# Straight code for the middle halves, and scatters of list entries paced by weight products, in a two-layer AdaLN and mixture-of-experts kernel

## The chip, the cores and the metric

The kernel runs on one core of a Trainium2 chip. The metric is the time of one execution on the device in microseconds (us). Five engines take part: TensorE (PE, matrix products), VectorE (DVE), ScalarE (ACT), GpSimd (POOL) and SyncE (SP, which only issues DMA transfers here). Each runs its own list of instructions and meets the others by semaphores; DMA transfers are issued from the lists of SP, ACT and POOL.

## The reference

Two layers work on x, 4 sequences of 1024 tokens with 1024 channels. Each layer first gates its input with a bidirectional scan (`_bi_wkv`), then runs a feed-forward part, and adds the result to x. The scan part takes k and v from a side input and decays per channel; it gives `base = sigmoid(x) * num / den`. The feed-forward part of layer 0 is one dense product. That of layer 1 is a shared expert and 32 routed ones, four for each token:

```python
def _L1_ffn_ref(x, norm_w, router_w, w1, w2, sg, su, sd):
    h = _rmsnorm(x, norm_w)
    flat = h.reshape(-1, H)
    scores = jax.nn.softmax(flat @ router_w.T, axis=-1)
    topk_w, topk_ids = lax.top_k(scores, K)
    topk_w = topk_w / jnp.sum(topk_w, axis=-1, keepdims=True)
    ...
    gu = lax.ragged_dot(xs, w1, group_sizes)
    ys = lax.ragged_dot(silu(g) * u, w2, group_sizes)
    ...
    shared = jax.nn.silu(flat @ sg) * (flat @ su) @ sd
    return residual + (routed + shared).reshape(B, S, H)

x = x + _L0_ffn_ref(_L0_cond_ref(x, ...), ...)
x = x + _L1_ffn_ref(_L1_cond_ref(x, ...), ...)
```

## The kernel before

**Stages.** The 4096 tokens are cut into 8 *halves* of 512. The scans work on 32 *blocks* of 128 channels by 1024 tokens; one block is a *unit* of work for DVE and ACT, with a clip on POOL. In the first stage eight units run alone while PE, ACT and SP split the shared weights into a high and a low part. Then, in half 0 to half 5, four units run interleaved with the 32 *steps* of a half. Halves 6 and 7 have no units left; DVE also does the routing there. Behind half 7 PE makes eight closing products, and then the loop over the experts follows, which takes the larger part of the time.

**A half.** PE makes one *weight product* at a step: 24 matmuls of 128 by 512 (L1385), with the weight piece streamed from DRAM by SP. Steps 0 to 15 hold eight products of layer 0's dense weight and eight products of the shared expert's last weight for the half before; steps 16 to 31 the 16 gate and up products of the shared expert. Half 0 has no half before it, so it makes 24 products, the others 32, and the eight that are still owed for half 7 are the closing products. Each raises the semaphore `product` by one. Between the products PE takes sums of squares for the norm (L1395), turns the finished output tiles by token (L1421), turns the normed tiles and makes the router's logits (L1405, L1407), and turns the logits (L1414).

**Loops.** PE has a loop of its own over the halves 1 to 5 (`with pe.Fori(1, HALVES - 2) as h`, L1493). SP, ACT and DVE share the frame `with_halves`, whose lines 323 to 326 hold their loop over the same halves, four units and 32 steps in each turn. In it the half is a register, and so are the addresses and the semaphore values that depend on it. Half 0 and the halves 6 and 7 are written out.

**The list.** Routing gives each token four places in a list of slots in DRAM, `slots_dram`. DVE places the choices of the first 28 tiles of 128 tokens (`EARLY`) near the end of half 6 and raises `entry_ready` to 1, and those of the last four tiles in half 7 and raises it to 2. POOL then writes the entries with indirect DMAs (`put_entries`, L541), four to a tile, 128 in all; four semaphores `put_out` count them in turn. Behind these stand in POOL's list: the wait for all scatters, the load of the whole list into SBUF (L573), and the gather of the first 128 rows that an expert needs (`gather_rows`, L515 to L521). PE turns each gathered tile (`transpose_x`, L1454), the first of them ahead of the last closing product:

```python
for o in range(CB):
    if o == CB - 1:
        transpose_x(0)
    product(HALVES, o - CB, ahi_s, alo_s, "a_lo_s" if o == 0 else None, (HALVES - 1) * CB)
    if o:
        out_by_token(HALVES - 1, o - 1)
out_by_token(HALVES - 1, CB - 1)
```

The second gather waits until PE has turned the first tile; ACT (L807) and DVE (L1300) split the turned rows into a high and a low part, and DVE adds the last closing product to the residual (`down`, L1198) behind that. Then the loop over the experts begins on PE (L1521).

Of the kernel before, what the change touches and what calls it, by code (L numbers as in the profile page):

```python
# [15 lines left out]
HALVES = TOK // HALF  # L16
# [3 lines left out]
STEPS = FILLS_PER_UNIT * UNITS_PER_HALF  # L20
# [69 lines left out]
def adaln_moe(nc, x_t, side_t, cond, w_all, u_all, lin_sb, norm_w, router_t, shared_w, expert_w, out):  # L90
# [12 lines left out]
    with ctx:  # L103
# [96 lines left out]
        s = {}  # L200
# [26 lines left out]
        def apart(eng):  # L227


            eng.sem_inc(s["apart"], 1)  # L230
# [74 lines left out]
        def with_halves(eng, unit, fill, tail, alone, weights=lambda: None):  # L305


            with eng.Fori(0, UNITS_PER_HALF - 1) as v:
                for par in range(2):
                    unit(2 * v + par, par, lambda i: alone(2 * v + par, i))  # L310
            last = 2 * UNITS_PER_HALF - 1
            unit(last - 1, 0, lambda i: alone(last - 1, i))

            def last_alone(i):
                fill(-1, STEPS - FILLS_PER_UNIT + i, first=False, prev=False, next_=True)
                alone(last, i)
                if i == FILLS_PER_UNIT - 1:
                    weights()

            unit(last, 1, last_alone)  # L320
            for q in range(UNITS_PER_HALF):
                unit(2 * UNITS_PER_HALF + q, q % 2, lambda i: fill(0, q * FILLS_PER_UNIT + i, first=True, prev=False, next_=True))
            with eng.Fori(1, HALVES - 2) as h:
                for q in range(UNITS_PER_HALF):
                    unit(h * UNITS_PER_HALF + (2 * UNITS_PER_HALF + q), q % 2,
                         lambda i: fill(h, q * FILLS_PER_UNIT + i, first=False, prev=True, next_=True))
            for h in range(HALVES - 2, HALVES):
                for i in range(STEPS):
                    fill(h, i, first=False, prev=True, next_=h < HALVES - 1)
            tail()  # L330
# [3 lines left out]
        def _(sp):  # L334
# [137 lines left out]
            for m in range(4):  # L472
                load_raw(0, m)
            with_halves(sp, unit, fill, tail, alone, weights)

            def load_weights(j):
# [11 lines left out]
        def _(pool):  # L488
# [45 lines left out]
            def put_entries(t):  # L534

                par = t % PUTS
                if t >= PUTS:
                    pool.wait_ge(put_sem[par], t // PUTS * (16 * TOPK))
                for k in range(TOPK):
                    apart(pool)  # L540
                    pool.indirect_dma_start(slots_dram[:, :],  # L541
                                            bass.IndirectOffsetOnAxis(where[:, t * TOPK + k:t * TOPK + k + 1].bitcast(u32), 0),
                                            entry[:, 2 * (t * TOPK + k):2 * (t * TOPK + k) + 2], None).then_inc(put_sem[par], 16)
# [19 lines left out]
            pool.wait_ge(s["fill_out"], 16)  # L563
            pool.wait_ge(s["entry_ready"], 1)
            for t in range(EARLY):
                put_entries(t)
            pool.wait_ge(s["entry_ready"], 2)
            for t in range(EARLY, TT):
# [26 lines left out]
        def _(sc):  # L595
# [225 lines left out]

            side_exp(0)
            with_halves(sc, unit, fill, tail, alone)

            def split_weights(j, q, g):
# [52 lines left out]
        def _(ve):  # L878
# [422 lines left out]

            ve.wait_ge(s["masks"], 9)
            with_halves(ve, unit, fill, tail, lambda u, i: None)

            def split_weights(j, q):
# [309 lines left out]
```

## Time and profile before

| | us |
|---|---|
| median of three runs | 4749.93 (4746.29 to 4753.65) |
| the profiled execution | 4746.82, span 4745.1 |
| PE busy | 4414.4 (93%) |
| DVE busy | 2589.6 (55%) |
| ACT busy | 1795.9 (38%) |
| POOL busy | 716.9 (15%) |
| weight products L1385 on PE, x6144 matmuls | 1453.8 |
| expert products L1521 and L1535 on PE | 1700.9 and 834.9 |

The shares are means over stages with different limits. The halves lie between about 344 and 2055 us of the span, the experts behind them. The page's line of 40 slices shows DVE at 80% and more up to the 14th slice, and at 10 to 50% from there on, while PE is at 90% and more from the fifth slice to the last but one. In the page's chain of the work that ended last, PE has 75%, DVE 13%, ACT 4%, "issue" (time in which the engine waited for nothing that the profile shows) 6%.

A busy PE is not PE at its peak: its clock is granted at one of two levels, and the granted clock of a stretch (1.00 is 2.4 GHz, 0.50 is 1.2 GHz) stands in the windows' own column.

### The profile page before, as it was taken

Reading aid. Unit: us, or ns where it says so; the run is one execution under the profiler, and the core shown is the slowest. Engines: PE = TensorE matmul, PEld = TensorE weight load, DVE = VectorE, ACT = ScalarE, POOL = GpSimd, SP = SyncE. Lnnn points to the kernel's source line nnn. Section 1 sums busy time; section 2 is a strip of 40 time slices with the busy share of each in tenths; the row PEclk is TensorE's granted clock in tenths of the full one; section 3 lists DMA queues with packets and bytes.
Section 4 is the critical chain, followed back from the end, with each engine's and each line's share of the span. In section 5 each row is a group of like instructions: output and inputs, shape, how many; then the busy total and the mean of one; then the engine's idle time right before and its main releaser. Section 6 shows DMA issues by size and latency. Waiting matters only on the chain.

```text
span 4745.1 us, 62332 instructions
## 1 busy us (share of the span) xinstructions
PE 4414.4 (93%) x19732; PEld 3524.3 (74%) x19735; DVE 2589.6 (55%) x2781; ACT 1795.9 (38%) x2596; POOL 716.9 (15%) x934
## 2 busy tenths in 40 slices
PE   4446999999999999999999999999999999999998
PEld 1124877777677877778888887888888878888787
DVE  8889999999999853433143333443432143333432
ACT  5555555555555422232132323333331142222331
POOL 1010000000000007311111111111111111111111
PEclk7778999999999999999999999999999999999999
DMA  5564767676676757664354544555553264444533
GB/s 209 212 227 171 274 248 270 229 271 238 219 277 242 277 191 234 208 219 111 62 164 111 150 133 141 183 157 155 179 148 80 57 197 130 110 115 112 162 106 62
DMA packets 247946, 835.20 MB, mean 176 GB/s; under 512 B 28160, under 2 KB 61056, under 8 KB 222976
## 3 DMA queue, kind: packets, MB, share of 16 engines
q1 hardware_dynamic: 172944, 572.77, 33.9%
q0 software_dynamic: 47728, 160.07, 15.7%
q10 hardware_dynamic: 27136, 100.67, 5.7%
q8 instruction: 68, 1.11, 0.1%
q14 instruction: 70, 0.57, 0.0%
HBM read 652.40 MB, written 181.01 MB: 176 GB/s over the span
## 4 chain that ended last, share of the span: by engine, by line
PE 75%; DVE 13%; issue 6%; ACT 4%; DMA 2%; DVEq 0%; ACTq 0%; SPq 0%; POOL 0%; POOLq 0%
PE ps L1521 35%; PE ps L1535 17%; PE ps L1385 16%; PE ps L1454 3%; DVE work L931 1%; PE ps L1510 1%; DVE work L925 1%; DVE work L948 1%; DMA out<-work 1%; DVE work L950 1%; DVE work L928 1%; DVE work L939 1%; PE ps L1407 1%; DVE work L952 1%; DVE work L936 1%
## 5 line engine op out<-in xcount | busy, mean ns | idle before, releaser
L1521 PE MATMUL ps<-halves 128*128 128x512 f32 x7152 | 1700.9, 394 | 25.6 <-DVE halves L1296 22.1
L1521 PEld LDWEIGHTS ps<-halves 128*128 128x128 f32 x7152 | 1339.8, 189 | 303.8 <-DVE halves L1296 24.3
L1385 PE MATMUL ps<-halves 128*128 128x512 f32 x6144 | 1453.8, 396 | 29.3 <-issue 29.3
L1385 PEld LDWEIGHTS ps<-halves 128*128 128x128 f32 x6144 | 1157.3, 189 | 302.8 <-issue 64.4
L1535 PE MATMUL ps<-halves 128*128 128x512 f32 x3576 | 834.9, 389 | 1.3 <-DVE halves L1316 1.3
L1535 PEld LDWEIGHTS ps<-halves 128*128 128x128 f32 x3576 | 671.1, 188 | 140.9 <-DVE halves L1316 1.6
L1300 DVE TENSOR_TENSOR halves<-ps,halves 128x1024 fp32r<-128x1024 f32 x150 | 183.7, 1224 | 881.2 <-ACT halves L807 881.2
L1296 DVE TENSOR_TENSOR halves<-work,halves 128x1024 fp32r<-128x1024 f32 (+1 forms) x320 | 440.7, 1433 | 116.1 <-ACT halves L811 116.1
L807 ACT ACTIVATE halves<-ps 128x1024 fp32r<-128x1024 f32 x150 | 154.0, 1027 | 849.6 <-PE ps L1521 849.6
L811 ACT ACTIVATE halves<-work 128x1024 fp32r<-128x1024 f32 (+1 forms) x320 | 369.7, 1221 | 97.0 <-PE ps L1535 66.5
L1316 DVE TENSOR_TENSOR halves<-ps,halves 128x256 fp32r<-128x256 f32 x298 | 112.1, 418 | 485.7 <-ACT halves L839 485.5
L550 POOL TENSOR_SCALAR work<-work 128x1024 f32<-128x1024 f32 x33 | 116.0, 3516 | 1460.9 <-DMA work<-side_t 1460.9
L839 ACT ACTIVATE halves<-ps 128x256 fp32r<-128x256 f32 x298 | 98.7, 383 | 546.6 <-PE ps L1510 546.6
L528 POOL COPY add_idx<-acc 128x1 int32 x149 | 27.2, 183 | 1616.4 <-DVE work L1322 1616.4
L1322 DVE TENSOR_SCALAR work<-ps,acc 128x512 f32<-128x512 f32 x149 | 111.5, 748 | 282.7 <-PE ps L1535 276.1
L531 POOL DMA_INDIRECT out<-work,add_idx x149 | 236.3, 1586 | 131.0 <-POOL add_idx L528 125.3
L1365 PE MATMUL ps<-plain,ident 128*128 128x512 f32 x128 | 89.1, 786 | 177.0 <-ACT halves L690 177.0
L845 ACT ACTIVATE work<-ps,acc 128x512 f32<-128x512 f32 x149 | 101.5, 681 | 395.6 <-PE ps L1535 388.4
L1365 PEld LDWEIGHTS ps<-plain,ident 128*128 128x128 f32 x128 | 30.4, 253 | 220.9 <-ACT halves L690 189.1
L521 POOL DMA_INDIRECT work<-rows_dram,row_idx x151 | 152.6, 1011 | 129.0 <-POOL row_idx L517 122.8
L1454 PE MATMUL ps<-ident,work 128*128 128x128 f32 x1200 | 155.5, 273 | 0.0
L931 DVE TENSOR_TENSOR_SCAN work<-decay,edge_in,work 128x1024 f32<-128x1024 f32 x64 | 153.2, 2394 | 1.1 <-ACT edge_in L635 1.1
(181 smaller groups left out, 3832.5 us busy)
## 6 DMA issues: line engine op xcount, KB each, us to landing
halves<-split_dram SPq DMA_DIRECT2D x512, 512.0 KB, 5.5
work<-expert_w SPq DMA_DIRECT2D x192, 1024.0 KB, 5.4
split_dram<-halves ACTq DMA_DIRECT2D x32, 1024.0 KB, 5.9
plain<-shared_w SPq DMA_DIRECT2D x32, 512.0 KB, 3.9
gated_dram<-work ACTq DMA_DIRECT2D x32, 512.0 KB, 3.7
work<-side_t ACTq DMA_DIRECT2D x32, 512.0 KB, 5.8
work<-x_t ACTq DMA_DIRECT2D x32, 512.0 KB, 5.2
ratio_dram<-work ACTq DMA_DIRECT2D x32, 512.0 KB, 3.1
```

The costliest lines, as they stand in the source:

```text
L521: pool.indirect_dma_start(hx, None, rows_dram[:, :], bass.IndirectOffsetOnAxis(row_idx[:, :].bitcast(u32), 0)).then_inc(s["rows_in"], 16)
L531: pool.indirect_dma_start(out[:, :], bass.IndirectOffsetOnAxis(add_idx[:, :].bitcast(u32), 0), y, None, compute_op=ALU.add).then_inc(s["y_ ...
L807: sc.activation(xhi, ps_xt[:, :], ACT.Copy).then_inc(s["x_hi"], 1)
L811: sc.activation(whi[q][:, part], staged(q, part), ACT.Copy).then_inc(s["w_hi"], 1)
L931: ve.tensor_tensor_scan(F[:, ::-1], d, F[:, ::-1], edge_in[:, 0:1], ALU.mult, ALU.add).then_inc(s["h_bwd"], 1)
L1296: ve.tensor_tensor(wlo[q][:, part], staged(q, part), whi[q][:, part].bitcast(f32), ALU.subtract).then_inc(s["w_lo"], 1)
L1300: ve.tensor_tensor(xlo, ps_xt[:, :], xhi.bitcast(f32), ALU.subtract).then_inc(s["x_lo"], 1)
L1365: pe.matmul(ps[m % 2][:, part], ident[:, :], raw_w[m][:, part], start=True, stop=False)
L1385: last = pe.matmul(bank(k % 4), w, op[:, part], start=(c == 0 and w is w_hi and op is hi), stop=(c == CB - 1 and w is w_lo))
L1454: last = pe.transpose(ps_xt[:, c * P:(c + 1) * P], hx[:, c * P:(c + 1) * P], ident[:, :])
L1521: last = pe.matmul(ps_h[:, a * 512:a * 512 + 512], xp[:, xk * P:(xk + 1) * P], wp[:, rhs], start=(xk == 0 and xp is xhi and wp is whi[q]), ...
L1535: last = pe.matmul(ps_y[:, h * 512:h * 512 + 512], ap_[:, (q * 2 + k) * P:(q * 2 + k + 1) * P], wp[:, rhs:rhs + 512], start=(q == 0 and k ...
```

## The change

The loop over the halves 1 to 5 of SP, ACT and DVE becomes a Python loop, so that its body stands five times in their lists, with constants for registers. PE's loop stays. And POOL waits, ahead of the four scatters of each early tile t, until 223 + t weight products are done; `HALVES` is 8 and `STEPS` is 32.

```diff
@@ -320,7 +320,7 @@
-            with eng.Fori(1, HALVES - 2) as h:
+            for h in range(1, HALVES - 2):
                 for q in range(UNITS_PER_HALF):
                     unit(h * UNITS_PER_HALF + (2 * UNITS_PER_HALF + q), q % 2,
                          lambda i: fill(h, q * FILLS_PER_UNIT + i, first=False, prev=True, next_=True))
@@ -563,6 +563,7 @@
             pool.wait_ge(s["entry_ready"], 1)
             for t in range(EARLY):
+                pool.wait_ge(s["product"], (HALVES - 1) * STEPS + t - 1)
                 put_entries(t)
             pool.wait_ge(s["entry_ready"], 2)
             for t in range(EARLY, TT):
```

The first scatters in POOL's list, as a difference (L541 is one indirect DMA; the brackets name the semaphores waited for; `put_out0` to `put_out3` are the four that count finished scatters):

```order
-L541 DMA slots_dram<-acc 131072x2 [waits entry_ready,ramp,fill_out]
-L541 DMA slots_dram<-acc 131072x2 x15
-L541 DMA slots_dram<-acc 131072x2 [waits put_out0]
+L541 DMA slots_dram<-acc 131072x2 [waits product,entry_ready,ramp,fill_out]
 L541 DMA slots_dram<-acc 131072x2 x3
-L541 DMA slots_dram<-acc 131072x2 [waits put_out1]
+L541 DMA slots_dram<-acc 131072x2 [waits product]
 L541 DMA slots_dram<-acc 131072x2 x3
```

The 16 scatters that stood in one row fall into groups of four, each behind a wait for `product`.

Where the early tiles end and the last four begin, in POOL's list of the kernel after, up to the first gather of rows (`work<-slots_dram` is the load of the list, L521 the gather):

```order
L541 DMA slots_dram<-acc 131072x2 [waits product,put_out3]
L541 DMA slots_dram<-acc 131072x2 x3
L541 DMA slots_dram<-acc 131072x2 [waits entry_ready,put_out0]
L541 DMA slots_dram<-acc 131072x2 x3
L541 DMA slots_dram<-acc 131072x2 [waits put_out1]
...
L574 DMA work<-slots_dram 128x2048 [waits put_out3,put_out2,res,put_out1,put_out0]
L515 TENSOR_LOAD work [waits cols_set,slots_in,z_out,zero_out]
...
L521 DMA work<-rows_dram,row_idx 128x1024 [waits listed_in,row_idx_set]
```

The last four tiles, the load and the gather keep their order; the tile ahead of them now waits for product 250.

At the end of a turn DVE's list before reads (L948 to L952 close a unit, L1168 is the first work of the next half):

```order
L948 SCALAR_TENSOR_TENSOR work<-work,low 128x1024
L950 SCALAR_TENSOR_TENSOR work<-work 128x1024
L952 SCALAR_TENSOR_TENSOR work<-work,neg_gain 128x1024
L323 REGISTER_ALU
L323 COMPARE_AND_BRANCH
L1168 TENSOR_TENSOR work<-ps,work 128x512
```

and after, with lines one lower:

```order
L949 SCALAR_TENSOR_TENSOR work<-work,low 128x1024
L951 SCALAR_TENSOR_TENSOR work<-work 128x1024
L953 SCALAR_TENSOR_TENSOR work<-work,neg_gain 128x1024
L1169 TENSOR_TENSOR work<-ps,work 128x512
L1175 TENSOR_TENSOR work<-ps,work 128x512
```

The branch is gone, and the order of the work is the same. SP and ACT change in the same way.

## Rows read from the trace of the kernel before

**Rows 1.** Windows of halves 3, 6, 7: length, busy us (instructions), clock, DMA.

```profile
core 0: us, PE busy (x) PEld busy (x) DVE busy (x) ACT busy (x) POOL busy (x), PEclk, DMA share, GB/s
958.30:1170.20 211.90, 203.63 (x869) 157.52 (x868) 194.92 (x174) 115.23 (x164) 14.53 (x4) 0.98 0.70 248
...
1591.20:1796.00 204.80, 199.21 (x871) 155.37 (x872) 114.79 (x176) 62.76 (x102) 10.38 (x12) 1.00 0.68 229
1796.00:2002.00 206.00, 200.03 (x875) 155.65 (x874) 72.56 (x150) 56.91 (x92) 121.47 (x123) 1.00 0.70 213
```

**Rows 2.** Timeline, PE, first and fourth turn: start, us, work [idle before].

```profile
750.92 1.41 PE L1385 MATMUL ps<-halves 128*128 128x512 f32 x5 [3.48 <-issue]
...
1383.46 1.80 PE L1385 MATMUL ps<-halves 128*128 128x512 f32 x4 [2.72 <-issue]
```

**Rows 3.** Chain of waits up to PE's restart at the second turn: start, us, work.

```profile
958.74 0.69 DVE halves L1189
959.44 1.81 issue
961.25 18.78 PE ps L1385 x69
```

**Rows 4.** Timeline, DVE, its first work behind its second turn.

```profile
966.84 0.69 DVE L1168 TENSOR_TENSOR work<-ps,work 128x512 f32<-128x512 f32 x1 [3.64 <-issue]
```

**Rows 5.** Timeline, PE, logits by token and first sums of squares, halves 0 to 4.

```profile
459.96 0.60 PE L1414 MATMUL ps<-ident,work 128*128 128x128 f32 x4
...
574.69 1.02 PE L1395 MATMUL ps<-work,ones 128*128 128x512 f32 x2
...
664.73 0.60 PE L1414 MATMUL ps<-ident,work 128*128 128x128 f32 x4
...
785.32 1.02 PE L1395 MATMUL ps<-work,ones 128*128 128x512 f32 x2
...
875.79 0.60 PE L1414 MATMUL ps<-ident,work 128*128 128x128 f32 x4
...
1087.60 0.60 PE L1414 MATMUL ps<-ident,work 128*128 128x128 f32 x4
...
1205.87 1.02 PE L1395 MATMUL ps<-work,ones 128*128 128x512 f32 x2
...
1298.03 0.60 PE L1414 MATMUL ps<-ident,work 128*128 128x128 f32 x4
```

**Rows 6.** Timeline, POOL, the last scatters, list load and first gather.

```profile
1960.78 0.97 POOL L541 DMA_INDIRECT slots_dram<-acc  x1 [2.10 <-issue]
...
1978.62 0.97 POOL L541 DMA_INDIRECT slots_dram<-acc  x1 [0.30 <-issue]
1983.48 0.60 POOL L573 DMA_DIRECT2D work<-slots_dram  x1 [3.89 <-DMA slots_dram<-acc]
...
1992.67 1.02 POOL L521 DMA_INDIRECT work<-rows_dram,row_idx  x1 [0.86 <-POOL row_idx L517]
```

**Rows 7.** Timeline, PE, from the second closing product to the experts.

```profile
2012.92 0.60 PE L1421 MATMUL ps<-ident,work 128*128 128x128 f32 x4
...
2042.96 1.04 PE L1454 MATMUL ps<-ident,work 128*128 128x128 f32 x8
2043.75 5.71 PE L1385 MATMUL ps<-halves 128*128 128x512 f32 x24
...
2053.35 1.12 PE L1421 MATMUL ps<-ident,work 128*128 128x128 f32 x4 [3.46 <-DVE work L1198]
2055.20 7.77 PE L1521 MATMUL ps<-halves 128*128 128x512 f32 x24 [0.73 <-issue]
```

**Rows 8.** The gathers of line L521, all 151: issue to landing.

```profile
DMA to landing us min/median/max: 3.9/4.5/9.2
```

**Rows 9.** DMA issues: work, count, KB each, median us to landing.

```profile
slots_dram<-plain POOLq DMA_DIRECT2D x1, 1024.0 KB, 4.9
work<-slots_dram POOLq DMA_DIRECT2D x1, 1024.0 KB, 6.9
```

**Rows 10.** Windows, the stretch between the halves and the experts; columns as above.

```profile
2050.00:2060.00 10.00, 5.91 (x16) 4.54 (x17) 1.82 (x2) 3.77 (x4) 0.00 (x0) 0.66 0.68 236
```

## The prediction

> **What bounds the kernel now.** Read first the windows, one for each half of 512 tokens [rows 1]. In half 3 TensorE (PE) is busy 203.6 of 211.9 us and VectorE (DVE) 194.9. In half 7, the last, PE is busy 200.0 of 206.0 us although POOL runs nearly all of the 128 scatters there (123 instructions), and in half 6, almost without scatters, 199.2 of 204.8. So PE sets the pace, in steps of one weight product (24 matmuls, 5.7 us), and its idle time under the scatters is 6.0 us against 5.6: they cost it next to nothing where they stand. Any cost of this change has to show as a new wait of PE, any gain as an old one that goes.
>
> Next read PE's restart at the turns of its loop over the halves 1 to 5. PE idles 3.48 us at the first turn and 2.72 us at the fourth [rows 2]; nothing that the profile shows releases it ("issue"). Then the chain that led to the second turn [rows 3]: DVE's last subtraction for the new half (L1189) ends at 959.4, and PE goes on only at 961.25. DVE itself idles 3.64 us at its own turn, until 966.84 [rows 4].
>
> Then compare halves with and without a turn, by two marks of PE in each: the first sum of squares (L1395, two in a row) and the logits by token (L1414) [rows 5]. From the mark L1414 to the next L1395 it takes 114.73 us into half 1, where no loop has turned yet, 120.59 into half 2 and 118.27 into half 4. So a turn costs PE 3.5 to 5.9 us. From L1395 to L1414 inside a half it takes 90.04 us in half 1, 90.47 in half 2 and 92.16 in half 4: a half behind a turn is 0.4 to 2.1 us longer in its second part.
>
> Last read the end of the halves. POOL's last scatter starts at 1978.62, the load of the whole slot list at 1983.48, the first gather of rows at 1992.67 [rows 6]; gathers land 4.5 us after issue in the median [rows 8], so these rows lie ready at about 1997. PE wants them at 2042.96, when it turns them (L1454) ahead of the last of the eight closing products [rows 7]. **That slack of 45.8 us is what the change spends.**
>
> **The change part by part: the scatters.** The 28 early tiles (4 scatters each) no longer run in one piece. Tile t waits for 223 + t weight products. Half 0 makes 24, the halves 1 to 7 make 32 each, so half 7 ends with number 248, and tile 27 waits for number 250, the second of the eight closing products. On PE that product ends at 2012.92, where the first transpose behind it starts [rows 7]. Tile 26 was let go one product (5.7 us) earlier and needs 4 x 1.27 = 5.1 us, so POOL is free by then. The pitch is (1978.62 - 1960.78) / 14 = 1.27 us [rows 6].
>
> Behind that wait stand in POOL's queue: tile 27's 4 scatters, the 16 scatters of the last four tiles (they run from about 1960 today [rows 6], and are now held back too), the wait for all scatters, the load of the slot list, the first gather. The way is serial:
> - product 250 ends 2012.9; from a semaphore to the start of an indirect DMA on POOL 0.86 (the idle time ahead of the gather [rows 6]): 2013.8
> - 19 pitches to the start of the 20th scatter, 24.2: 2038.0
> - from the last scatter's start to the load of the list 4.86: 2042.8
> - from there to the first gather 9.19: 2052.0
> - until its rows land 4.5: 2056.5
>
> PE comes to L1454 at 2042.96 as before, since nothing ahead of it changes, and waits **13.6 us**. What follows L1454 hangs on it in the same order: the split of these rows on ACT and DVE, the last product, the second gather (POOL waits for the transpose), the first product of the experts. So all of it moves by this amount. If PE got to the tail earlier, product 250 would come earlier by the same, and the wait would stay.
>
> Ends for this term: the load of the list takes 6.9 us, and a transfer of the same size to the same tensor 4.9 [rows 9]; the engines carry little at that time, so 2.0 less is possible. The fastest gather landed in 3.9, the slowest in 9.2 [rows 8]. Without the 0.86 too, the lower end is 13.6 - 2.0 - 0.6 - 0.9 = 10.1 us, the upper 13.6 + 4.7 = 18.3. I take 13.6: it copies the rows of the same instructions.
>
> **The clock behind the wait.** In 2050 to 2060, where PE idles for 3.46 and 0.73 us, the mean granted clock is 0.66, so a part of the stretch ran at the lower level, 1.2 instead of 2.4 GHz [rows 10]; the product that starts there takes 7.77 us against 5.71 of the one before [rows 7]. A wait of 13.6 us should do the same to the closing product: + 2.1 us. Nothing, if the clock is back by then; 4.2, if a second product is hit that isn't hit today. I take 2.1.
>
> **Straight code on SP, ACT and DVE.** Their loop over halves 1 to 5 goes; PE keeps its own (L1493, one line lower after). What goes are four turns on each of three engines and the register arithmetic of addresses and waits. A turn costs DVE 3.64 us [rows 4], four 14.6, but that lies beside PE's own turn: DVE had finished what PE needs before PE restarted [rows 3], and half 1, entered without any turn, shows how a half runs when nobody comes late. The cover is PE's own turn: were it gone too, DVE's would be next. So I cost the 3.5 to 5.9 us of PE's turn as staying, and count as gain what a half behind a turn takes longer in its second part: 4 x 0.4 = 1.7 us up to 4 x 2.1 = 8.5, and nothing if those were the clock. I take **- 1.7**, since half 2 is the ordinary half and half 4 the odd one. More code to fetch: halves 6 and 7 are straight code today and PE is busy 97% in them [rows 1], so 0.
>
> The Trainium skill ("Runtime: NRT & Kernel Launch", Instruction fetch mechanics) says that a taken branch whose target isn't at hand makes the engine fetch before it goes on, and that kernels therefore like to be unrolled. The 3.64 us of DVE agree that a turn stalls the engine that takes it; if all four of DVE's turns were on the path the sum would be 14.6 us lower, about zero instead of 14.
>
> **Scatters out of the middle.** At most the 6.0 - 5.6 = 0.4 us of idle PE comes back [rows 1]; I take 0.
>
> **Sum.** 13.6 + 2.1 - 1.7 = 14.0 us. The profiled execution took 4746.8 us (span 4745.1), so 4760.8 by it; it lies 3.1 us under the median of the three runs, 4749.9, so 4763.9 by the median, which is what I forecast: **4764 us**. The ends give 10.1 + 0 - 8.5 = + 1.6 and 18.3 + 4.2 - 0 = + 22.5 us: 4752 to 4772.
>
> **The rivals.**
> - *Not slower: the turns come back.* PE's slow restart would be due to the late SP, ACT and DVE, not to its own branch, and straight code would save the whole 3.5 to 5.9 us at each of four turns, 14 to 23 us. Then 14 + 2 = 16 minus 16 to 25 gives 0 to - 9: 4741 to 4750, say 4746. For it: DVE's turn lies within ten microseconds of PE's [rows 3, 4]. Against it: PE has its own branch there, and restarts 1.8 us after DVE is done [rows 3]. It decides if PE's gap at the turn falls under about 1 us. Chance 0.10. By the rule that the Trainium skill gives on branches, in the place named above, this is the case to expect; PE's own branch, which stays, is a branch by that rule too.
> - *The wait is given back by the experts.* Behind L1454 PE waits 3.46 and 0.73 us today [rows 7]; if those waits were for weights that are loaded and split while PE stands still, they would go: 14.0 - 4.2 - 2.1 (the slow product at 2055.20) = + 7.7, so 4758, within 0.2%. Against it: the 3.46 us wait is for L1198, which DVE runs behind the split of the very rows that come late. Chance 0.12.
> - *The last scatters land late.* They now run beside the closing products and the first experts' weights; with a gather of 9.2 us the sum is + 18.7 to + 22.5: 4769 to 4772. Chance 0.06.
> - *No wait at all.* The rows would be there by 2042.96 only if 20 scatters, the load and the gather took less than 30 us from product 250; they take 43.6 by the rows. Chance 0.02; then about 4748.
>
> **How the numbers follow.** My case has 0.70, with its own range 4757 to 4769. The range of 8 in 10 takes in the second and third rival: **4753 to 4772**. A measurement of this kernel can tell about 0.2%, 9.5 us, from no change, so slower means over 4759.4. Of my 0.70 some 0.04 lie below that. Slower: 0.66 + 0.06 + 0.02 of the second rival = 0.74. Same: 0.04 + 0.10 + 0.07 of the first + 0.02 = 0.23. Faster than 4740.4: 0.03, the far end of the first.
>
> **What would show it.** PE's row L1454 (one line lower after) ahead of the last closing product should carry an idle time of 10 to 18 us released by the gather's DMA or by POOL; POOL's last scatter should start about 25 us behind product 250, some 60 us later than today; the window of that stretch should show a granted clock under 1. PE's four gaps at its turns should still be there, at 2.7 to 3.5 us, while DVE's 3.64 is gone. The forecast is wrong if those four gaps shrink, if the rows are there before PE asks, or if the first expert's products start without the wait that they have today.

## The result and the profile after

The kernel after takes 4765.47 us (median of 10 runs, 4761.50 to 4767.34), the kernel before 4747.35 us beside it (10 runs, 4740.59 to 4754.55). The ratio is 1.0035, 95% interval 1.0025 to 1.0045: slower, by 12 to 21 us, and by the medians 18.1. The forecast was 4764 us, with a range of 4753 to 4772. The profiled execution of after took 4761.2 us, its span is 14.4 us longer than before's (4759.5 against 4745.1).

From the page of after, the chain of the work that ended last, and two groups of PE (line, operation, count, busy, mean ns, then idle time and releaser):

```profile
PE 79%; DVE 11%; issue 4%; ACT 3%; DMA 1%; POOL 1%; ACTq 0%; DVEq 0%; SPq 0%; POOLq 0%
...
L1386 PE MATMUL ps<-halves 128*128 128x512 f32 x6144 | 1453.5, 396 | 29.2 <-issue 29.2
...
L1455 PE MATMUL ps<-ident,work 128*128 128x128 f32 x1200 | 156.4, 274 | 11.9 <-DMA work<-rows_dram,row_idx 11.9
```

The weight products are as busy as before (1453.5 against 1453.8 us) and their idle time for "issue" still stands there (29.2 against 29.3 us). New is a wait of 11.9 us at the transposes of the gathered rows. The timeline of PE over the closing products shows it in place (start, us, work, idle before it and releaser); it answers to [rows 7]:

```profile
2014.33 0.66 PE L1422 MATMUL ps<-ident,work 128*128 128x128 f32 x4 [0.95 <-DVE work L1199]
...
2044.00 0.60 PE L1422 MATMUL ps<-ident,work 128*128 128x128 f32 x4
2056.52 1.97 PE L1455 MATMUL ps<-ident,work 128*128 128x128 f32 x8 [11.93 <-DMA work<-rows_dram,row_idx]
2058.14 6.83 PE L1386 MATMUL ps<-halves 128*128 128x512 f32 x24
...
2068.87 1.11 PE L1422 MATMUL ps<-ident,work 128*128 128x128 f32 x4 [3.46 <-DVE work L1199]
2070.71 7.33 PE L1522 MATMUL ps<-halves 128*128 128x512 f32 x24 [0.73 <-issue]
```

The experts start at 2070.71 instead of 2055.20, 15.5 us later, and that is the whole loss between these two executions: the part behind it is 1.1 us shorter than before. POOL's timeline shows where the 11.93 us come from; it answers to [rows 6]:

```profile
2012.58 1.94 POOL L541 DMA_INDIRECT slots_dram<-acc  x1 [0.30 <-issue]
2014.82 1.43 POOL L541 DMA_INDIRECT slots_dram<-acc  x1 [0.30 <-issue]
...
2041.12 1.22 POOL L541 DMA_INDIRECT slots_dram<-acc  x1 [0.30 <-issue]
2044.17 0.59 POOL L574 DMA_DIRECT2D work<-slots_dram  x1 [1.83 <-DMA slots_dram<-acc]
...
2051.96 1.02 POOL L521 DMA_INDIRECT work<-rows_dram,row_idx  x1 [0.81 <-POOL row_idx L517]
```

The second row is the first of the 20 scatters behind product 250, the third the last of them. The last scatter starts 62.5 us later than before, the gather 59.3 us later, and with that the 45.8 us of slack are gone.

The other half of the change shows in PE's timeline at the four turns of its loop, as [rows 2] did:

```profile
752.15 13.22 PE L1386 MATMUL ps<-halves 128*128 128x512 f32 x50 [3.02 <-issue]
...
962.84 12.53 PE L1386 MATMUL ps<-halves 128*128 128x512 f32 x54 [2.77 <-issue]
...
1173.57 11.63 PE L1386 MATMUL ps<-halves 128*128 128x512 f32 x44 [3.38 <-issue]
...
1383.39 11.86 PE L1386 MATMUL ps<-halves 128*128 128x512 f32 x44 [2.72 <-issue]
```

All four gaps are still there: they add up to 11.9 us, in before to 11.7 (the first was 3.48 and is 3.02, the third was 2.78 and is 3.38). DVE's gap is gone. Its first work behind the second turn, which stood behind 3.64 us of idle time in [rows 4], now has none:

```profile
963.93 0.68 DVE L1169 TENSOR_TENSOR work<-ps,work 128x512 f32<-128x512 f32 x1
```

In half 7 PE turns the logits at 1918.31, against 1918.01 before: the straight code has given nothing that shows.

### The profile page after: what moved, and what is told of

Same layout as the page of the kernel before. It is cut to its first block, busy times and chain, and to the rows that moved or that the text cites. A ratio compares the mean times of both kernels' runs of the same rounds, so it can differ in the third digit from the quotient of the medians.

```text
span 4759.5 us, 60567 instructions
## 1 busy us (share of the span) xinstructions
PE 4416.2 (93%) x19732; PEld 3525.5 (74%) x19735; DVE 2589.7 (54%) x2781; ACT 1795.0 (38%) x2596; POOL 709.7 (15%) x934
## 4 chain that ended last, share of the span: by engine, by line
PE 79%; DVE 11%; issue 4%; ACT 3%; DMA 1%; POOL 1%; ACTq 0%; DVEq 0%; SPq 0%; POOLq 0%
PE ps L1522 34%; PE ps L1386 20%; PE ps L1536 17%; PE ps L1455 3%; PE ps L1511 1%; DVE work L926 1%; DVE work L932 1%; PE ps L1408 1%; PE ps L1396 1%; DVE work L949 1%; DVE work L929 1%; DVE work L951 1%; DVE work L940 1%; DMA out<-work 1%; POOL slots_dram L541 1%
## 5 line engine op out<-in xcount | busy, mean ns | idle before, releaser
L1386 PE MATMUL ps<-halves 128*128 128x512 f32 x6144 | 1453.5, 396 | 29.2 <-issue 29.2
L1297 DVE TENSOR_TENSOR halves<-work,halves 128x1024 fp32r<-128x1024 f32 (+1 forms) x320 | 440.4, 1433 | 117.0 <-ACT halves L812 117.0
L521 POOL DMA_INDIRECT work<-rows_dram,row_idx x151 | 152.6, 1010 | 123.4 <-POOL row_idx L517 117.3
L1455 PE MATMUL ps<-ident,work 128*128 128x128 f32 x1200 | 156.4, 274 | 11.9 <-DMA work<-rows_dram,row_idx 11.9
```

What stands on the lines that cost most here:

```text
L521: pool.indirect_dma_start(hx, None, rows_dram[:, :], bass.IndirectOffsetOnAxis(row_idx[:, :].bitcast(u32), 0)).then_inc(s["rows_in"], 16)
L1297: ve.tensor_tensor(wlo[q][:, part], staged(q, part), whi[q][:, part].bitcast(f32), ALU.subtract).then_inc(s["w_lo"], 1)
L1386: last = pe.matmul(bank(k % 4), w, op[:, part], start=(c == 0 and w is w_hi and op is hi), stop=(c == CB - 1 and w is w_lo))
L1455: last = pe.transpose(ps_xt[:, c * P:(c + 1) * P], hx[:, c * P:(c + 1) * P], ident[:, :])
```

## The experiments

Two theories stood against each other. Mine: the waits on `product` make the whole loss, and the straight code hides behind PE's own turn. The rival: the straight code gains the turns back (14 to 23 us), and something else loses more. All kernels are compared with runs of the kernel before on the same chip, at 4745.2 to 4746.1 us in the median.

### Each half of the change alone

`e1_straight_only`:

```diff
-            with eng.Fori(1, HALVES - 2) as h:
+            for h in range(1, HALVES - 2):
                 for q in range(UNITS_PER_HALF):
```

> Only the loop over the halves 1 to 5 of SP, ACT and DVE is written out; POOL scatters as in the kernel before. My theory (the scatters' wait is the whole loss, the turns of SP, ACT and DVE lie beside PE's own turn): within 2 us of the kernel before, since the marks L1414 of PE in the kernel after stand 0.3 us later in half 7 than before; PE's four gaps at its turns stay at 2.7 to 3.5 us. The rival that straight code saves time by itself: 4 to 14 us faster. The rival that straight code costs time (more code to fetch): 2 us or more slower, with PE's halves longer.

Measured: 4749.96 us, ratio 1.0009 [1.0000, 1.0019], so between no change and 9 us slower. The waits of PE from 740 to 1600 us, the halves 2 to 5 with all four turns (line, waited for: us in total, times, longest):

```profile
PE ps L1405 <- DVE work L1220: 13.8, 4, 3.6
PE ps L1385 <- issue: 10.7, 4, 2.9
```

The four gaps of "issue" at L1385 stay. The gain of the rival isn't there, nor is the small one that I had put in. The median lies 4.7 us over before, outside the 2 us that were expected, so the times don't rule out a small cost of the straight code. The trace doesn't show one in these halves: from the logits of half 1 to those of half 5, PE takes 842.4 us here and 843.9 before. Where the 4.7 us lie stays open.

`e2_waits_only`:

```diff
             for t in range(EARLY):
+                pool.wait_ge(s["product"], (HALVES - 1) * STEPS + t - 1)
                 put_entries(t)
```

> Only POOL's waits for weight products are added; the loops of SP, ACT and DVE stay. My theory: the whole loss is here, 13 to 18 us over the kernel before, with PE idle for 11 to 13 us ahead of the first turned rows (L1454), and the closing product behind that at 6.8 us instead of 5.7. The rival that the straight code carries a part of the loss: under 10 us.

Measured: 4761.64 us, ratio 1.0034 [1.0021, 1.0046], 16.4 us over before and so, within the intervals, the whole loss of the change. PE's timeline at the tail:

```profile
2055.47 1.97 PE L1455 MATMUL ps<-ident,work 128*128 128x128 f32 x8 [13.09 <-DMA work<-rows_dram,row_idx]
2057.09 6.76 PE L1386 MATMUL ps<-halves 128*128 128x512 f32 x24
```

A wait of 13.09 us, with the slow product behind it. The loss belongs to the waits.

### The wait moved by two products

`e5_waits_2_earlier` and `e6_waits_2_later`, against after:

```diff
-                pool.wait_ge(s["product"], (HALVES - 1) * STEPS + t - 1)
+                pool.wait_ge(s["product"], (HALVES - 1) * STEPS + t - 3)
```

> As the kernel after, but each early tile waits for two weight products less (221 + t), so tile 27 goes behind the last product of half 7. My theory, a serial way from that product to the turned rows that has 44 us and a slack that is used up: the rows land 11 to 12 us earlier, PE's wait ahead of L1455 falls from 11.9 us to under 2, and the time falls from 18 to 1 to 6 us over the kernel before. A rival, the scatters cost by running beside the closing products and the experts' weights and not by coming late: less than half of the 18 us goes.

```diff
-                pool.wait_ge(s["product"], (HALVES - 1) * STEPS + t - 1)
+                pool.wait_ge(s["product"], (HALVES - 1) * STEPS + t + 1)
```

> As the kernel after, but each early tile waits for two weight products more (225 + t). Serial way: PE's wait grows by two closing products of 5.9 us, from 11.9 to about 24 us, and the time to 28 to 31 us over the kernel before. Rival, the wait is given back further on, so that the time doesn't follow it: under 24 us.

Later came out as expected: 4775.26 us, ratio 1.0063 [1.0048, 1.0079], 29.3 us over before. The wait grows from 11.93 to 23.42 us, two steps of a closing product with its transposes (5.93 us each) less 0.4:

```profile
2065.60 1.97 PE L1455 MATMUL ps<-ident,work 128*128 128x128 f32 x8 [23.42 <-DMA work<-rows_dram,row_idx]
```

Earlier did not: 4756.32 us, ratio 1.0020 [1.0010, 1.0029], still 10.3 us over before, where 1 to 6 were expected. By the time alone less than half of the 18 us went, which was the rival's sign. The traces speak against the rival's mechanism: the closing products beside the scatters take 5.71 to 5.75 us in this run and in after, as in before, and PE still waits for late rows. The wait is 4.86 us, and the transposes and the product behind it take 2.2 us more than in [rows 7]; where the other 3 us lie isn't shown. PE and POOL of that run:

```profile
2052.65 1.97 PE L1455 MATMUL ps<-ident,work 128*128 128x128 f32 x8 [4.86 <-DMA work<-rows_dram,row_idx]
```

```profile
2031.90 1.82 POOL L541 DMA_INDIRECT slots_dram<-acc  x1 [0.30 <-issue]
2040.15 0.59 POOL L574 DMA_DIRECT2D work<-slots_dram  x1 [6.42 <-DMA slots_dram<-acc]
```

From the last scatter's start to the load of the list it takes 8.25 us here, 3.05 in after and 4.86 before. The windows of that stretch in this run and in after (columns as in [rows 1]; the two before the last number are clock and DMA share):

```profile
2031.00:2041.00 10.00, 10.00 (x47) 8.26 (x47) 3.14 (x3) 2.18 (x3) 3.02 (x3) 1.00 0.71 239
```

```profile
2041.00:2044.00 3.00, 3.00 (x15) 2.40 (x15) 0.50 (x1) 0.00 (x0) 1.22 (x1) 1.00 0.08 19
```

Where it took 8.25 us the 16 DMA engines were 71% busy, where it took 3.05 us 8%. The scatters that moved forward end beside transfers that SP still issues, pieces for the closing products and weights of the first expert, and 5.2 of the 11.9 us that two products give were lost again. That this traffic is the cause wasn't tested, and the busy share alone doesn't settle it. Here are the windows from the last scatter's start to the load, first in before, then in the run with straight code alone:

```profile
1978.62:1983.48 4.86, 4.86 (x22) 3.64 (x21) 2.11 (x5) 0.63 (x1) 0.97 (x2) 1.00 0.52 183
```

```profile
1981.09:1984.22 3.13, 3.13 (x14) 2.24 (x13) 1.92 (x5) 0.63 (x1) 0.97 (x2) 1.00 0.60 192
```

It took 4.86 us beside engines that were 52% busy, and only 3.13 beside 60%. What decides this time is open.

### The clock behind the wait

`e7_busy_wait` keeps PE at work during the wait, with 48 matmuls into a PSUM bank whose content nobody needs any more:

```diff
                 if o == CB - 1:
+                    pe.wait_ge(s["l_acc"], HALVES)
+                    for i in range(48):
+                        pe.matmul(Z_BANK, ahi_s[:, 0:P], alo_s[:, 0:HALF], start=(i == 0), stop=(i == 47))
                     transpose_x(0)
```

> As the kernel after, with 48 added matmuls of 128 by 512 ahead of the first turned rows, about 11 us of PE work whose result nobody reads (it goes into a part of PSUM that is free then). If the lower granted clock behind the wait is what makes the closing product 6.8 instead of 5.7 us and the transposes 1.97 instead of 1.04: both go back, the wait shrinks to about 1 us, and the time falls by 1.5 to 2.5 us against the kernel after (16 us over before). If they are slow for another reason, such as DMA traffic: they stay slow. If the added work is not wholly hidden: the time rises.

```profile
2044.14 11.14 PE L1502 MATMUL ps<-halves 128*128 128x512 f32 x48
2056.31 1.09 PE L1455 MATMUL ps<-ident,work 128*128 128x128 f32 x8 [1.02 <-DMA work<-rows_dram,row_idx]
2057.16 5.75 PE L1386 MATMUL ps<-halves 128*128 128x512 f32 x24
```

The windows 2044 to 2056 and 2056 to 2066, first of after, then of this run:

```profile
2044.00:2056.00 12.00, 0.59 (x5) 0.35 (x3) 1.92 (x2) 1.54 (x2) 1.93 (x4) 0.62 0.49 153
2056.00:2066.00 10.00, 8.89 (x36) 7.36 (x36) 0.00 (x0) 0.56 (x2) 1.26 (x3) 0.77 0.15 53
```

```profile
2044.00:2056.00 12.00, 11.29 (x52) 9.05 (x50) 1.92 (x2) 1.54 (x2) 1.87 (x4) 1.00 0.49 153
2056.00:2066.00 10.00, 7.03 (x36) 5.75 (x36) 1.08 (x1) 1.51 (x2) 1.27 (x3) 1.00 0.23 81
```

The clock stays at the upper level, the transposes take 1.09 us instead of 1.97 and the product 5.75 instead of 6.83: 2.0 us, while the rows come at nearly the same time (2056.31 and 2056.52). DMA traffic isn't what made them slow: its share is the same in the first window (0.49) and higher in this run in the second (0.23 against 0.15). The medians can't tell 2 us, and the fall that was expected isn't seen in them: 4765.76 us, ratio 1.0041 [1.0025, 1.0056], 19.8 us over before. So the size is shown by the trace alone.

### Whose turn sets the pace

`e4_pe_straight` writes out PE's loop alone, `e3_all_straight` that and the loop of SP, ACT and DVE; the scatters are as before in both.

```diff
-            with pe.Fori(1, HALVES - 2) as h:
+            for h in range(1, HALVES - 2):
                 half(h, False)
```

> Only PE's loop is written out; SP, ACT and DVE keep theirs with a turn of 3.6 us on DVE. If DVE's turn becomes the limit once PE's is gone, as the prediction put it: PE waits some 1 to 3.6 us for DVE in each half, and 4 to 14 us of the gain of the kernel with all loops written out are lost. If DVE's spare time takes the turn up: within 2 us of that kernel, 14 to 23 us faster than before.

> The loop over the halves is written out on all four engines, PE too; the scatters run as before. If PE's own turn is what costs 3.5 to 5.9 us at each of four turns: 14 to 23 us faster than the kernel before, PE's gaps at the turns are gone and no lower granted clock follows there. If DVE is the limit as soon as PE's turn goes (195 us busy of a half of 211): 4 to 10 us faster, and PE waits for DVE inside the halves instead.

PE alone: 4742.47 us, ratio 0.9996 [0.9987, 1.0005]. All: 4728.90 us, ratio 0.9961 [0.9948, 0.9975]. Neither edit by itself can be told from no change (1.0009 and 0.9996); together they save 12 to 25 us. So with PE alone written out most of the gain is lost, which was the sign that DVE's turn becomes the limit. Two more kernels ask which of SP, ACT and DVE it is. PE's loop is written out in both, the scatters are as before, and `with_halves` has an argument that says who else has straight code:

```diff
-            with_halves(ve, unit, fill, tail, lambda u, i: None)
+            with_halves(ve, unit, fill, tail, lambda u, i: None, straight=True)
```

PE and DVE straight, SP and ACT in their loops:

> The loop written out on PE and DVE; SP and ACT keep theirs; scatters as before. PE alone written out gave 2 us, all four engines 18.5. If it is DVE's turn (3.6 us of idle time on a nearly full engine) that takes the place of PE's: 15 to 20 us faster than before, as with all four. If it is the turn of ACT or SP: 0 to 6 us faster, as with PE alone. In between: both count.

PE, ACT and SP straight, DVE in its loop:

> The loop written out on PE, ACT and SP; DVE alone keeps its loop. If DVE's turn is the one that takes the place of PE's: 0 to 6 us faster than before, as with PE alone, and PE's waits for DVE (L1198) at the steps behind a turn stay. If it is the turn of ACT or SP: 15 to 20 us faster.

Measured: with DVE 4728.88 us, ratio 0.9964 [0.9952, 0.9976]; without DVE 4746.59 us, ratio 1.0003 [0.9994, 1.0012], where 0 to 6 us less than before were expected. So the turn behind PE's is DVE's, and SP's and ACT's cost nothing that shows. Two marks of PE show how the two cover each other, the logits by token (L1421 here) and the first sums of squares (L1402 here), halves 1 to 3. With DVE straight:

```profile
667.56 0.60 PE L1421 MATMUL ps<-ident,work 128*128 128x128 f32 x4
...
782.75 1.02 PE L1402 MATMUL ps<-work,ones 128*128 128x512 f32 x2
...
873.13 0.60 PE L1421 MATMUL ps<-ident,work 128*128 128x128 f32 x4
...
988.32 1.02 PE L1402 MATMUL ps<-work,ones 128*128 128x512 f32 x2
...
1079.43 0.60 PE L1421 MATMUL ps<-ident,work 128*128 128x128 f32 x4
```

With DVE in its loop:

```profile
667.44 0.60 PE L1421 MATMUL ps<-ident,work 128*128 128x128 f32 x4
...
782.63 1.02 PE L1402 MATMUL ps<-work,ones 128*128 128x512 f32 x2
...
876.92 0.60 PE L1421 MATMUL ps<-ident,work 128*128 128x128 f32 x4
...
992.10 1.02 PE L1402 MATMUL ps<-work,ones 128*128 128x512 f32 x2
...
1089.48 0.60 PE L1421 MATMUL ps<-ident,work 128*128 128x128 f32 x4
```

Across the turn, from L1421 to L1402, both take 115.2 us twice, where before took 120.59 into half 2 [rows 5]. In the second part, from L1402 to L1421, the run with DVE straight takes 90.38 and 91.11 us, the other 94.29 and 97.38. PE crosses the turn without a stop, and then meets DVE, which still idles at its own turn and is late all through the half:

```profile
968.55 0.69 DVE L1175 TENSOR_TENSOR work<-ps,work 128x512 f32<-128x512 f32 x1 [4.19 <-issue]
```

```profile
995.01 0.66 PE L1428 MATMUL ps<-ident,work 128*128 128x128 f32 x4 [1.89 <-DVE work L1205]
...
1011.39 1.08 PE L1428 MATMUL ps<-ident,work 128*128 128x128 f32 x4 [2.15 <-ACT work L730]
...
1067.87 0.66 PE L1412 MATMUL ps<-ident,work 128*128 128x128 f32 x4 [3.41 <-DVE work L1227]
```

The rows of PE's waits between 740 and 1600 us add up to 34.8 us before, 34.1 with SP, ACT and DVE straight, 35.8 with PE straight, 35.3 with PE, ACT and SP straight, and 24.5 with PE and DVE, 25.0 with all: 10.3 us less with PE and DVE. The granted clock, added up over windows of 1 us, stands at the lower level for 27.3 us of that stretch before and for 6.8 with PE and DVE straight; at half the speed these 20.5 us cost half, an estimate of 10.2. The two make 20.5 us. The windows from the logits of half 1 to those of half 5 bear this out, first before, then with PE and DVE straight:

```profile
664.73:1508.62 843.89, 808.48 (x3473) 626.00 (x3472) 781.09 (x693) 460.62 (x653) 54.77 (x16) 0.98 0.70 250
```

```profile
667.56:1490.80 823.24, 798.32 (x3474) 621.33 (x3473) 780.76 (x693) 460.98 (x653) 52.26 (x16) 1.00 0.71 256
```

They last 843.9 and 823.2 us, 20.7 less; PE is busy 10.2 us less for the same work and idle 10.5 us less. Waits and clock explain the gain in full.

`e8_all_straight_spread` writes out all loops and keeps the paced scatters, each nine products earlier than after has them:

```diff
-                pool.wait_ge(s["product"], (HALVES - 1) * STEPS + t - 1)
+                pool.wait_ge(s["product"], (HALVES - 1) * STEPS + t - 10)
```

> The loop written out on all four engines, and the scatters paced by weight products as in the kernel after, but each nine products earlier (214 + t), so that the rows are there some 30 us before PE wants them. If pacing by itself gains nothing, because the scatters in one piece cost PE nothing: as the kernel with all four loops written out, 0.4% (18 us) faster than before, within 3 us. If pacing helps once the wait is gone: more than 21 us faster. If the spread scatters cost something: less than 15 us.

Measured: 4727.17 us, ratio 0.9958 [0.9945, 0.9972], as without the pacing (0.9961). Spread scatters bring nothing and cost nothing that shows while there is slack behind them. This kernel, the one with all loops written out and the one with PE and DVE are the fastest, 0.4% under before.

## Why the prediction was right, and where it was off

**The wait ahead of the last closing product: right, 13.6 us forecast, 11.93 in after, 13.09 with the waits alone.** The rows were in use at 2056.52, forecast as 2056.5, but errors cancel in that. The first of the 20 scatters started at 2014.82, not 2013.8, since the scatter ahead of it took 1.94 us and POOL wasn't free. The 19 pitches took 26.3 us, not 24.2: some scatters took 1.1 to 1.8 us instead of 0.97. The slow ones, with the one ahead of the 20, are those that start while DVE splits a piece of the first expert's weights (L1297, named with its line of after), and each ends 0.83 to 0.85 us behind the end of that DVE work. Seven scatters in after show it; DVE wasn't taken away to test it. One pair of rows:

```profile
2028.44 1.23 DVE L1297 TENSOR_TENSOR halves<-work,halves 128x1024 fp32r<-128x1024 f32 x1 [0.83 <-ACT halves L812]
```

```profile
2028.72 1.79 POOL L541 DMA_INDIRECT slots_dram<-acc  x1 [0.30 <-issue]
```

The load of the list came 3.05 us behind the last scatter, not 4.86, the gather 7.79 behind that, not 9.19, and the rows 4.56 behind the gather, not 4.5. The wait is 1.7 us shorter than forecast because PE was 1.6 us later: it ran 0.3 us behind in half 7 and met a wait of 0.95 us for DVE ahead of 2014.33 that [rows 7] don't have. With the waits alone PE didn't meet that one, so it needn't belong to the change.

**The clock: right, 2.1 forecast, 2.0 measured** (1.97 against 1.04 us for the transposes, 6.83 against 5.71 for the product). The forecast put all of it on the closing product; that got 1.1, the transposes 0.9. Keeping PE busy takes it away.

**Straight code: the step that was mis-sized, - 1.7 forecast, between 0 and + 9 us measured** with that edit alone. The 0.4 us by which the second part of a half behind a turn was longer did not come from DVE's turn: that part is 90.44 us in half 2 with the edit alone and 90.47 before [rows 5]. With the edit alone:

```profile
786.94 1.02 PE L1395 MATMUL ps<-work,ones 128*128 128x512 f32 x2
...
877.38 0.60 PE L1414 MATMUL ps<-ident,work 128*128 128x128 f32 x4
```

The 0.4 us lie within what one execution differs from another: the same part of half 1, ahead of any turn, takes 90.04 us in before and 90.72 with the waits alone, whose code is the same up to there. The price of DVE's turns was off too: 14.6 us was four times one gap, and the four gaps of before, 2.21, 3.64, 1.83 and 3.78, make 11.5. The claim under it held: PE's own turn is the cover, and DVE's is next when it goes. By the Trainium skill ("Runtime: NRT & Kernel Launch", Instruction fetch mechanics) kernels like to be unrolled because a taken branch can stall for a fetch. The stops at the turns agree (PE 2.72 to 3.38 us in after, DVE 4.19 at one of its own), though no run shows that they are fetches. But unrolling three of four engines saved nothing that shows: while one of the two loops that cover each other stays, so does the stop.

**The rivals.** *The turns come back* falls for this change: PE's four gaps are there in full, 11.9 us against 11.7. It is true of another one, with PE's loop written out too. *The wait is given back by the experts* falls: the waits of 3.46 and 0.73 us stand behind the late rows as before, and only 1.1 us came back later. *The last scatters land late* isn't seen in after, but the run with waits two products earlier is such a case: 8.25 us instead of 4.86. *No wait* falls.

**The sum:** + 14.0 us forecast, as 13.6 + 2.1 - 1.7; + 14.4 in the spans, as PE's 1.6 us later arrival, 11.9 of wait, 2.0 of clock, less 1.1 behind the start of the experts. The 1.7 us that the straight code didn't give and the 1.7 that the wait fell short cancel; that the sum is this near is partly luck. So is the nearness of 4764 to 4765.47 us: the medians lie 18.1 us apart, not 14.0, but the forecast started from a median of three runs, 4749.9, where the ten runs of before have 4747.35.

## What to carry to other kernels

When work is held back until another engine has counted to a number, write down everything that stands in its queue behind the last count, to the first consumer, and compare it with the slack; what is over comes out on the path, here with a slow clock on top, and the way itself can get longer when it moves (one step of it took 8.25 us instead of 3.05). Before a loop is written out on some engines, look for an engine that keeps its own loop and would stop at the same place: two stops that cover each other go only together (here + 5 us with SP, ACT and DVE written out, - 3 with PE, - 17 with PE and DVE; the first two can't be told from nothing).

## What the runs showed of the hardware

The time from the last indirect scatter's start until the next transfer may rely on it is no constant: 3.05 us with DMA engines 8% busy, 4.86 with 52%, 8.25 with 71%, but 3.13 with 60%, so the busy share alone doesn't set it. Scatters that started beside a subtraction of DVE (L1297) took 1.10 to 1.94 us instead of 0.97 in after. And straight code did not fetch more instructions: of the page's two rows of instruction queues, q8 shows 68 packets in both kernels, q14 70 before and 46 in after.

```profile
q14 instruction: 46, 0.38, 0.0%
```
